# Three early weight loads requested ahead of the first adapter, and the angles' loads behind it

### What does this kernel compute?

```python
# layer 0: one adapter matrix for each batch, chosen by an id
y = einsum('bsi,boi->bso', x, weight[adapter_ids])
# then a base product with bias, and top-2 of 8 low-rank experts
logits = einsum('bsd,ed->bse', y, gate_w)
weights, selected = top_k(logits, 2);  weights = softmax(weights)
result = einsum('bsd,od->bso', y, base_w) + base_b
w_full = sum(one_hot(selected, 8) * weights[..., None], axis=2)
low = einsum('bsd,erd->ebsr', y, lora_A)
result += 2 * einsum('ebsr,eor,bse->bso', low, lora_B, w_full)
x = x + result
# layer 1: attention over a paged cache (RMS norm and rotary angles on q and k), then a gated FFN
pos = cache_seqlens[:, None] + arange(seqlen)[None, :]
cos, sin = cos(pos * inv_freq), sin(pos * inv_freq)
```

### Which lines change?

SyncE's queue: the loads of base (`baseT`, 1024 KB), of the logits' and low-rank down weights (`lgT`, 272 KB) and of the low-rank up weights (`loraBT`, 256 KB) are requested right behind the first xT, ahead of the first adapter. The three loads of the angles move behind the first adapter, and the third adapter ahead of the bias and the first x. ScalarE makes all three high parts ahead of the first copy of y; VectorE makes all three low parts behind the angles and ahead of batch 0; the second half of the angles (`quarter_on`) moves into batch 0. TensorE waits once for three low parts ahead of the first logits product.

```diff
--- before.py
+++ after.py
@@ -231,22 +231,22 @@
 
         sp.dma_start(ids[:, :], t["lora_id"].rearrange("(o b) -> o b", o=1)).then_inc(s_ids, 16)
         sp.dma_start(xT_raw[0], t["xT"][0:1].rearrange("o (k p) n -> p (o k) n", p=128)).then_inc(s_w[0], 16)
-        sp.dma_start(seq_i[:, :], rows(t["seq"], B)).then_inc(s_ang, 16)
-        sp.dma_start(tok[:, :], t["tok"]).then_inc(s_ang, 16)
-        sp.dma_start(invf[:, :], rows(t["invf"], 64)).then_inc(s_ang, 16)
+        sp.dma_start(base_raw[:, :, :], t["baseT"].rearrange("(k p) n -> p k n", p=128)).then_inc(s_base, 16)
+        sp.dma_start(lg_raw, t["lgT"].rearrange("(k p) n -> p k n", p=128)).then_inc(s_low_w, 16)
+        sp.dma_start(lb_raw, t["loraBT"]).then_inc(s_lb, 16)
         sp.wait_ge(s_ids, 16)
         first = sp.value_load(ids[0:1, 0:1], min_val=0, max_val=7)
         sp.dma_start(w_raw[0][:, 0:HK2], t["loraT"][bass.ds(first, 1), 0:D // 2].rearrange("o (k p) n -> p (o k) n", p=128)).then_inc(s_w0[0], 16)
         sp.dma_start(w_raw[0][:, HK2:KT], t["loraT"][bass.ds(first, 1), D // 2:D].rearrange("o (k p) n -> p (o k) n", p=128)).then_inc(s_w0[1], 16)
+        sp.dma_start(seq_i[:, :], rows(t["seq"], B)).then_inc(s_ang, 16)
+        sp.dma_start(tok[:, :], t["tok"]).then_inc(s_ang, 16)
+        sp.dma_start(invf[:, :], rows(t["invf"], 64)).then_inc(s_ang, 16)
         sp.dma_start(ident[:, :], t["ident"]).then_inc(s_ident, 16)
         load_w(1)
-        sp.dma_start(lg_raw, t["lgT"].rearrange("(k p) n -> p k n", p=128)).then_inc(s_low_w, 16)
-        sp.dma_start(base_raw[:, :, :], t["baseT"].rearrange("(k p) n -> p k n", p=128)).then_inc(s_base, 16)
-        sp.dma_start(lb_raw, t["loraBT"]).then_inc(s_lb, 16)
         sp.dma_start(iota8[:, :], rows(t["expert"], E0)).then_inc(s_iota, 16)
+        load_w(2)
         sp.dma_start(bias, rows(t["base_b"], D)).then_inc(s_bias, 16)
         load_x(0, 0)
-        load_w(2)
         load_wg(0, 0)
         sp.dma_start(keyno, t["keyno"].rearrange("(o n) -> o n", o=1).to_broadcast([B, L])).then_inc(s_const, 16)
         sp.dma_start(seq_ci[:, :], t["seq"].rearrange("(b o) -> b o", o=1)).then_inc(s_const, 16)
@@ -430,13 +430,7 @@
                 x1T_parts(n - 2)
             y_parts(n)
             if n == 0:
-
-                for half in range(2):
-                    part = slice(HK2 * half, HK2 * (half + 1))
-                    dve.wait_ge(s_whi, 2 + half)
-                    V.tensor_tensor(base_lo[:, part], base_raw[:, part], base_hi[:, part].bitcast(F32), ALU.subtract).then_inc(s_wlo, 1)
-                dve.wait_ge(s_whi, 4)
-                V.tensor_tensor(lb_lo, lb_raw, lb_hi.bitcast(F32), ALU.subtract).then_inc(s_wlo, 1)
+                quarter_on()
             if n > 0:
                 low_parts(n - 1)
             gates(n, None if n == 0 else 1 - slot, rotate_q if n == B - 1 else None,
@@ -452,9 +446,14 @@
         link(V.tensor_tensor(ang, pos[:, :].unsqueeze(2).to_broadcast([128, B, 64]),
                              invf[:, :].unsqueeze(1).to_broadcast([128, B, 64]), ALU.mult))
         angles()
-        dve.wait_ge(s_whi, 1)
+        for half in range(2):
+            part = slice(HK2 * half, HK2 * (half + 1))
+            dve.wait_ge(s_whi, 1 + half)
+            V.tensor_tensor(base_lo[:, part], base_raw[:, part], base_hi[:, part].bitcast(F32), ALU.subtract).then_inc(s_wlo, 1)
+        dve.wait_ge(s_whi, 3)
         V.tensor_tensor(lg_lo, lg_raw, lg_hi.bitcast(F32), ALU.subtract).then_inc(s_wlo, 1)
-        quarter_on()
+        dve.wait_ge(s_whi, 4)
+        V.tensor_tensor(lb_lo, lb_raw, lb_hi.bitcast(F32), ALU.subtract).then_inc(s_wlo, 1)
         schedule(step)
         x1T_parts(B - 2)
         return (lambda: low_parts(B - 1)), (lambda: finish(B - 1, 1)), (lambda: x1T_parts(B - 1)), (lambda: dve.wait_ge(s_mst, 16))
@@ -503,11 +502,6 @@
             if n == 0:
                 act.wait_ge(s_red, 1)
                 A.activation(trig[0], red[0], ACT.Sin).then_inc(s_trig, 1)
-                act.wait_ge(s_base, 16)
-                A.activation(base_hi[:, 0:HK2], base_raw[:, 0:HK2], ACT.Copy).then_inc(s_whi, 1)
-                A.activation(base_hi[:, HK2:KT], base_raw[:, HK2:KT], ACT.Copy).then_inc(s_whi, 1)
-                act.wait_ge(s_lb, 16)
-                A.activation(lb_hi, lb_raw, ACT.Copy).then_inc(s_whi, 1)
                 act.wait_ge(s_red, 2)
                 A.activation(trig[1], red[1], ACT.Sin).then_inc(s_trig, 1)
             if n > 0:
@@ -528,9 +522,14 @@
             if n == B - 2:
                 cached_hi()
 
-        y_copy(0)
+        act.wait_ge(s_base, 16)
+        A.activation(base_hi[:, 0:HK2], base_raw[:, 0:HK2], ACT.Copy).then_inc(s_whi, 1)
+        A.activation(base_hi[:, HK2:KT], base_raw[:, HK2:KT], ACT.Copy).then_inc(s_whi, 1)
         act.wait_ge(s_low_w, 16)
         A.activation(lg_hi, lg_raw, ACT.Copy).then_inc(s_whi, 1)
+        act.wait_ge(s_lb, 16)
+        A.activation(lb_hi, lb_raw, ACT.Copy).then_inc(s_whi, 1)
+        y_copy(0)
         schedule(step)
         x1T_hi(B - 2)
 
@@ -540,12 +539,10 @@
     def tensor(pe, project_kv, project_q):
         PE = nc.tensor
 
-        def product(out, pairs, start=True, stop=True, second=None):
+        def product(out, pairs, start=True, stop=True):
 
             terms = [(a[i], w[j]) for i, j in ((0, 0), (0, 1), (1, 0)) for a, w in pairs]
             for m, (a, w) in enumerate(terms):
-                if second is not None and m == len(pairs):
-                    pe.wait_ge(*second)
                 mm = PE.matmul(out, a, w, start=start and m == 0, stop=stop and m == len(terms) - 1)
             return mm
 
@@ -589,18 +586,16 @@
             if n > 0:
                 low_turn(n - 1)
             if n == 0:
-                pe.wait_ge(s_wlo, 1)
+                pe.wait_ge(s_wlo, 3)
             pe.wait_ge(s_ylo, n + 1)
             product(p_lg[:, 0:NLG], [((yT_hi[:, k, :], yT_lo[:, k, :]), (lg_hi[:, k, :], lg_lo[:, k, :]))
                                      for k in range(KT)]).then_inc(s_lg, 1)
-            if n == 0:
-                pe.wait_ge(s_whi, 3)
-            else:
+            if n > 0:
                 if n == 1:
                     pe.wait_ge(s_wlo, 4)
                 low_out(n - 1, 1 - slot)
             product(p_r[slot][:, :], [((yT_hi[:, k, :], yT_lo[:, k, :]), (base_hi[:, k, :], base_lo[:, k, :]))
-                                      for k in range(KT)], stop=False, second=(s_wlo, 3) if n == 0 else None).then_inc(s_base_mm, 1)
+                                      for k in range(KT)], stop=False).then_inc(s_base_mm, 1)
             if n > 0:
                 x1_turn(n - 1)
             if n == B - 2:
```

### Where does the old version spend its time?

One profiled execution on the slowest core, in us unless ns is written; L12 is line 12 of the kernel. 1 busy time (PEld: TensorE's weight loads), 2 busy tenths in 40 slices (PEclk: granted clock), 3 DMA queues, 4 the chain that ended last, 5 costly groups with the idle time before them and its releaser, 6 DMA issues.

```text
span 1237.4 us, 32486 instructions
## 1 busy us (share of the span) xinstructions
PE 1225.3 (99%) x7162; PEld 1056.0 (85%) x7162; DVE 859.6 (69%) x2203; ACT 720.3 (58%) x1953; POOL 675.3 (55%) x741
## 2 busy tenths in 40 slices
PE   8999999999999999999999999999999999999998
PEld 4778888888888888888888888888888888888887
DVE  4656677676677676677676677676676776776665
ACT  3336656666655666655666655666665666555622
POOL 0546566655566655566655566655566655566300
PEclk9999999999999999999999999999999999999999
DMA  8965434344334344333334333334333434334301
GB/s 276 340 189 151 114 89 113 106 112 109 109 92 114 106 111 111 109 92 111 108 110 113 99 101 108 111 106 117 99 101 107 113 106 117 90 109 106 90 23 46
DMA packets 216778, 143.31 MB, mean 116 GB/s; under 512 B 163875, under 2 KB 177324, under 8 KB 216756
## 3 DMA queue, kind: packets, MB, share of 16 engines
q1 hardware_dynamic: 191476, 77.31, 24.7%
q10 hardware_dynamic: 20160, 48.96, 11.2%
q0 software_dynamic: 5120, 16.78, 4.9%
HBM read 134.43 MB, written 8.53 MB: 116 GB/s over the span
## 4 chain that ended last, share of the span: by engine, by line
PE 96%; DVE 1%; ACT 1%; DMA 1%; SPq 0%; POOL 0%; issue 0%; ACTq 0%; POOLq 0%
PE b_o L1178 18%; PE bank L1150 18%; PE b_y L1165 14%; PE b_q L1123 14%; PE bank L1171 12%; PE b_kv L1112 7%; PE b_q L1133 2%; PE b_kv L560 2%; PE b_o L768 1%; PE bank L549 1%; PE bank L740 1%; PE b_y L549 1%; DMA junk<-in_lgT 1%; PE b_o L549 1%; PE b_kv L1130 1%
## 5 line engine op out<-in xcount | busy, mean ns | idle before, releaser
L1304 ACT ACTIVATE P<-P,nb,rstd 128x640 f32<-128x640 f32 x252 | 231.7, 920 | 324.6 <-DVE nb L1432 318.1
L1426 DVE CUSTOM_DVE_ANT_0 P<-bank,mask 128x640 f32<-128x640 f32 x256 | 211.0, 824 | 121.8 <-PE bank L1150 114.4
L1280 ACT ACTIVATE pT_hi<-bank 128x512 fp32r<-128x512 f32 x320 | 179.5, 613 | 58.9 <-PE bank L1171 58.9
L1408 DVE TENSOR_TENSOR pT_lo<-bank,pT_hi 128x512 fp32r<-128x512 f32 x320 | 201.6, 675 | 1.4 <-ACT pT_hi L1280 1.4
L1534 POOL TENSOR_TENSOR oT_lo<-oT,oT_hi 128x512 fp32r<-128x512 f32 x64 | 82.5, 1289 | 196.2 <-ACT oT_hi L1284 196.1
L1171 PEld LDWEIGHTS bank<-ident,P 128*128 128x128 f32 x1280 | 146.4, 140 | 36.3 <-ACT P L1304 18.3
L1171 PE MATMUL bank<-ident,P 128*128 128x128 f32 x1280 | 174.4, 275 | 0.7 <-ACT P L1349 0.7
L1178 PE MATMUL b_o<-pT_hi,v_hi 128*128 128x512 f32 x320 | 138.3, 432 | 1.3 <-DVE pT_lo L1408 1.3
L1123 PE MATMUL b_q<-wg_hi,xT 128*128 (+1 forms) x512 | 138.2, 391 | 0.0
L1178 PE MATMUL b_o<-pT_lo,v_hi 128*128 128x512 f32 x320 | 126.3, 395 | 0.0
L1178 PE MATMUL b_o<-pT_hi,v_lo 128*128 128x512 f32 x320 | 125.6, 393 | 0.0
(11 more groups left out here) (243 smaller groups left out, 2661.2 us busy)
## 6 DMA issues: line engine op xcount, KB each, us to landing
xT<-x1T_dram ACTq DMA_DIRECT2D x62, 512.0 KB, 4.2
wg_raw<-in_wg SPq DMA_DIRECT2D x71, 320.0 KB, 4.1
raw<-in_kT SPq DMA_DIRECT2D x1024, 16.0 KB
bc<-rden_dram SPq DMA_DIRECT2D x64, 256.0 KB, 3.1
mask<-mask_dram ACTq DMA_DIRECT2D x62, 160.0 KB, 4.4
adapter<-in_loraT SPq DMA_DIRECT2D x5, 1024.0 KB, 7.1
x1T_dram<-base_raw ACTq DMA_DIRECT2D x8, 512.0 KB, 4.6
adapter<-in_xT SPq DMA_DIRECT2D x8, 256.0 KB, 9.2
```

The lines of the kernel that those rows point to most:

```text
L1280: A.activation(pT_hi[:, k % NPT], bank[(k % 4) // 2][:, 512 * (k % 2):512 * (k % 2) + 512], ACT.Copy).then_inc(s_pth, 1)
L1304: A.activation(P[:, h], P[:, h], ACT.Exp, bias=nb[:, h:h + 1], scale=rstd[:, par, h:h + 1], accum_out=den[:, h:h + 1]).then_inc(s_ex, 1)
L1408: V.tensor_tensor(pT_lo[:, k % NPT], bank[(k % 4) // 2][:, 512 * (k % 2):512 * (k % 2) + 512], pT_hi[:, k % NPT].bitcast(F32), ALU.subtrac ...
L1426: V.tensor_tensor_reduce(out=halves(P[:, h]), in0=bank[h % 2][:, :].rearrange("p (t n) -> p t n", t=2)[:, :, 0:NKEY // 2], in1=halves(mask ...
```

### How long did it take before?

| what | us |
|---|---|
| time, median of 3 | 1239.4 |
| time of the profiled execution | 1239.64 |
| its span | 1237.4 |
| TensorE busy | 1225.3 |
| VectorE busy | 859.6 |
| ScalarE busy | 720.3 |
| first adapter product starts | 7.66 |
| second adapter product starts | 15.29 |
| first logits product starts | 19.84 |
| TensorE's wait ahead of the second pass of the first base product | 0.26 |
| chain of waits: share of TensorE | 96% |

### Faster or slower?

The kernel needs nearly the same time, 0.27% more.

Over 11 runs of each on the same chips the changed kernel took 1242.11 us (1241.30 to 1242.87) and the kernel before 1238.66 us (1237.47 to 1241.01): 3.45 us slower, a ratio of 1.0027 with a 95% interval from 1.0019 to 1.0035. The two profiled executions took 1239.64 and 1242.45 us, spans 1237.4 and 1240.2 us; their 2.8 us are what the traces can place. The other 0.6 us of the medians' difference are not placed: the profiled execution of the kernel before lies 1 us above its median.

A forecast was written before the change was run, and what follows sets the result against it. TensorE was taken to bound the kernel, held at the head by landing loads, then VectorE. Logits 0.7 us later, base's end about 0.4 later, with later landings 0.8 us in all: 1240.2 us, range 1238.5 to 1243.8.

The forecast's parts named there:

- the sum: Head to end: logits product 0.7 us later, base product's end about 0.4 later, with later landings 0.8 us: 1240.2 us.
- for later landings: After the head: an allowance that takes the delay from about 0.4 us at base's end to 0.8 us.
- The first adapter: Head: 1.59 MB goes ahead, 4.5 us at 357 GB/s, of which 2.3 us delays its first product to about 10 us.
- The second adapter: Head: about as many bytes ahead as were mostly moved before; product starts at 16 us, done by 19.7 us.
- VectorE's angles: Head: loads stand behind the first adapter, 2.64 MB, 7.4 us; start about 11.3 us, end 16.0, logits at about 20.5.
- the strongest way to slower: Head: TensorE idle 6.98 to about 10 us, clock falls, first adapter's 3.67 us product doubles; 1244 us. No separate chance.
- a quarter microsecond from base's second pass: Head, after the logits: base's second pass no longer waits, so the base product ends only about 0.4 us later.
- TensorE waits for next to nothing after that: After the base product: TensorE hardly waits, so the head's delay goes to the end; 0.8 us taken with later landings.

### Why was the prediction right or wrong?

**The main cause.** The changed order of requests on SyncE's queue makes the loss, and the moved splits do not: with that order alone, and all other code as before, the kernel took 1242.92 us against 1239.24 us beside it, a ratio of 1.0030 (1.0015 to 1.0044), where the full change has 1.0027 (1.0019 to 1.0035). In the trace the loss is 1.28 us in the head, where the first adapter and the angles of the rotary tables both land late behind the base weights, and 1.31 us in batch 3 of layer 0, where ScalarE waits 5.57 us instead of 3.17 for a store and TensorE then has to wait too. The order was tried as a whole: which of the moved requests makes the store late is not shown.

**Direction and range.** The forecast was 1240.2 us, 0.8 us slower than 1239.4, with 1238.5 to 1243.8 as its range. The measured 1242.11 us lies in it, 3.45 us above the 1238.66 of the runs beside it. The side was right and the size about a quarter of the measured one. "Same", within 0.2%, had been held likelier (0.65) than "slower" (0.30); the measured ratio of 1.0027 lies above that bound, with an interval that reaches down to 1.0019. That the time lies in the range is in part luck: the only way to a time well above 1240.2 us that was named is the fall of the clock, and that fall cost nothing measurable, while the loss came from VectorE's late angles and from a store for which the sum has no term. The sum had 0.4 us for the head, which measured 1.28 us, and 0.4 us more "for later landings", without a source; the store's part alone was 1.31 us.

**The first adapter.** Forecast: its product starts at about 10 us. It started at 10.51 us instead of 7.66, 2.85 us later where 2.3 had been estimated. The mechanism was right: 1.59 MB went ahead of it, from 3 to 5 us at 252 and 356 GB/s where the kernel before had moved 101 and 22.

**The second adapter.** Forecast: its product starts at 16 us. In the changed kernel TensorE came too late to show it; with more products of zeros ahead its product started at 16.34 us without a wait, so it had landed by then. Nothing in the time hung on it.

**VectorE's angles.** Forecast: the angles start at 11.3 us and the logits can start at 20.5. They started at 12.72 us, and the last low part was done at 21.55 us. This is the term of the sum that was mis-sized. It was worked out as bytes over a rate, 2.64 MB at 357 GB/s, which gives 7.4 us, from a start of 3.9 us that it does not name. SyncE requested the last of the three loads at 6.48 us, and it took 6.2 us to land; by 12 us 3.14 MB had been moved, more than all that was requested up to it (2.94 MB with the first xT), so bytes of the second adapter, requested behind it, went before it had landed. Bytes ahead at one rate were not the whole of it. The angles began 1.4 us later than forecast, the work behind them took 4.2 us instead of 4.5, and VectorE's part of the logits was ready 1.05 us later.

**The clock.** The sum left it out and the strongest way to slower held it: TensorE idle from 6.98 to about 10 us, clock fallen, for 1244 us. The fall came: idle 4.29 us (the products of zeros were done at 6.22 us here and not at 6.98), granted clock 0.50 from 12 us, product 5.37 us instead of 3.67. The price given to it was wrong. With nine more products of zeros the clock stayed at full and the product took 3.67 us; the logits started at 21.54 instead of 21.70 us, which is just what VectorE was earlier in that execution, and the time was 1242.12 us, as with the change alone. VectorE held the head in both. With the order of requests alone VectorE was done at 20.16 us, and TensorE, its clock fallen as well, held the head: the third adapter product started at 26.40 us, as against 26.32 with the full change. So either limit alone makes the head's loss, and neither was taken away alone with profit; both at once was tried only together with edits that made the first adapter land later. With the angles' loads put in front of base, VectorE's limit went and the first adapter's product started at 11.85 us instead of 10.51, for 1244.32 us; with them requested from ScalarE's queue, and more zeros, it started at 11.83 us, for 1243.44 us. Neither place was better.

**What came back.** Forecast: a quarter microsecond from base's second pass. From the start of the first logits product to the third adapter product it was 5.20 us before and 4.62 us after, so 0.58 us came back: the second of base's three passes starts 0.97 us after the first instead of 1.43 (the trace called 0.26 us of that idle), and the third 0.93 us after the second instead of 1.05. The first logits product started 1.86 us later than before, and 1.86 less 0.58 is the 1.28 us of the head.

**The step that failed.** "TensorE waits for next to nothing after that, so the delay goes to the end." The delay went to the end, but another 1.31 us joined it. The trace of before shows ScalarE waiting 3.17 us in batch 3 for the store of batch 0's result (x1T), whose buffer it has to overwrite, and that TensorE did not wait there; the prediction read only TensorE's waits and took them as fixed. In fact TensorE's slack behind these stores was small: over the changed kernel and seven variants of it the step from the fifth to the sixth adapter product lost ScalarE's wait for the store less 4.2 to 4.3 us, and the kernel before already used 4.04 us of that at the next store. The store took 8.1 us instead of 6.4, ScalarE waited 5.57 us, and the step lost 1.31 us, 1.07 of them as a wait of TensorE. The same wait stood in the kernel with the order alone (1.22 us) and with more zeros (1.47 us), so it goes with the order of requests: in all eight kernels with base in front the store took 7.0 to 8.5 us. Why the store takes longer stays open. Two guesses were tried. Holding adapter 6 back until the store had landed shortened the store to about 7.0 us and removed that wait, but the later stores were waited for instead, and of 1.31 us 1.15 us stayed lost (1243.00 us). Requesting adapter 4 as late as before left the wait at 1.14 us (1243.28 us), though the loads ahead of the store ran as full as in the kernel before. The stores and the loads share DMA engines that are near full there (365 to 412 GB/s in eight of the ten stretches of 1 us between 39 and 49 us of the changed kernel), but they were about as full in the kernel before (371 to 428 in eight of ten), so the load on them does not explain the difference; which transfer does is not shown.

### What carries over to other kernels?

A load moved to the front of a queue is paid for by everything requested behind it, so list each reader of the loads behind it, the small ones too, and take for each the later of its request time and the bytes ahead. Before filling one engine's idle time, look what the next engine is doing: here two limits ended within 0.15 us of each other, and mending one gave nothing. And look for waits of helper engines on stores near the change, not only for those of the bottleneck: a helper's wait that costs nothing yet says how much slack is used, not how much is left. Here 4.25 us could be taken, 4.04 were in use, and 5.57 cost 1.31.

### What did the runs show of the hardware?

Three small loads to all 128 partitions (4, 0.5 and 32 KB) delay a large one more than their bytes. In the five kernels that had them behind it, the first adapter's product started at 10.30 to 10.75 us. Requested from SyncE's queue ahead of base they made that 11.85 and 11.78 us, later by about the 1.4 us of their requests; requested from ScalarE's queue, with no request time on SyncE's, they made it 11.83 us. At 380 GB/s, a rate of the stretches above, their 37 KB would be 0.1 us (an estimate).

How long TensorE sat idle did not tell when the clock fell. After 1.93 us idle it stayed full. In the changed kernel (4.29 us idle) it fell, but only about a microsecond after the product had begun; with the angles in front and more zeros (2.76 us idle) it fell more than a microsecond into the product; with the angles in front alone (4.42 us idle) it fell before the product, which then took 6.35 us.

The clock column does not tell of the start. TensorE's weight loads for the zeros in the changed kernel, start and busy time:

```profile
4.10 0.15 PEld L606 LDWEIGHTS b_q<-mask 128*128 128x128 bf16 x1 [0.28 <-issue]
4.52 1.20 PEld L606 LDWEIGHTS b_q<-mask 128*128 128x128 bf16 x6 [0.28 <-issue]
```

The products follow each other in 0.43 us at first and then in about half that, though the column has 1.00 throughout; in the kernel before, the change comes only at about 6 us, with the same start. The Trainium skill says in TensorE: Matmul & The Clock Gate, section "What's actually happening", that the default state of TensorE's clock is throttled and that activity releases it. The trace agrees in the spacing, and shows that the moment of release differs by over a microsecond between the profiled executions of the two kernels, which issue the same products there.
